# First attention's weights as one maximum and minimum read from PSUM, the keys' factor moved into the values

**Trace summary.** How to read it: one execution, slowest core, us unless ns; L and a number is a source line. 1 busy time by engine, 2 the same in 40 slices (tenths; PEclk the granted TensorE clock), 3 DMA queues, 4 the chain that set the end, 5 groups by cost and what they waited for, 6 DMA issues and landing times.

```text
span 141.4 us, 2708 instructions; the slowest of 8 cores (136.5 to 141.4 us)
## 1 busy us (share of the span) xinstructions
PE 123.3 (87%) x782; PEld 92.7 (66%) x782; DVE 121.4 (86%) x421; ACT 98.8 (70%) x235; POOL 60.6 (43%) x104
## 2 busy tenths in 40 slices
PE   6999996799999999999999999999976997793910
PEld 2577462799489849998799787795764654462410
DVE  6448989988999999999999688898999959979861
ACT  4017999979998999696245848587976969767000
POOL 1001084355008850950962686325438276800331
PEclk9968999599999999999999999999999689599595
DMA  4799960000000000000000000000000000010012
GB/s 141 163 292 247 301 206 13 0 2 0 0 5 0 2 0 0 2 5 0 0 5 0 0 5 0 0 0 5 0 0 0 0 5 2 0 37 0 0 37 74
DMA packets 4573, 5.47 MB, mean 39 GB/s; under 512 B 336, under 2 KB 3920, under 8 KB 4560
## 3 DMA queue, kind: packets, MB, share of 16 engines
q1 hardware_dynamic: 4560, 5.32, 13.4%
HBM read 4.79 MB, written 0.52 MB: 38 GB/s over the span
## 4 chain that ended last, share of the span: by engine, by line
DVE 41%; PE 35%; ACT 8%; issue 8%; POOL 5%; POOLq 1%; DVEq 0%; ACTq 0%
DVE Wt L973 14%; DVE zsum L995 10%; PE bank L595 7%; PE bank L512 6%; ACT Wt L716 6%; PE bank L622 3%; PE bank L498 3%; DVE x L1025 2%; PE bank L551 2%; PE bank L440 2%; DVE tanh L1049 2%; DVE gate L1042 2%; PE bank L470 2%; PE bank L524 2%; PE bank L423 1%
## 5 line engine op out<-in xcount | busy, mean ns | idle before, releaser
L716 ACT ACTIVATE Wt<-bank,nE,E 128x256 f32<-128x256 f32 x96 | 46.2, 590 | 1.4 <-PE bank L479 1.3
L973 DVE SCALAR_TENSOR_TENSOR Wt<-Wt,E,limit 128x256 f32<-128x256 f32 x96 | 44.3, 527 | 0.8 <-ACT Wt L716 0.7
L512 PE MATMUL bank<-G,Wt 128*128 128x129 f32 x256 | 32.4, 284 | 2.2 <-ACT Wt L716 2.0
L512 PEld LDWEIGHTS bank<-G,Wt 128*128 128x128 f32 x256 | 31.2, 200 | 3.6 <-ACT Wt L716 3.1
L995 DVE SCALAR_TENSOR_TENSOR zsum<-bank,rden,zsum 128x128 f32<-128x128 f32 x56 | 15.5, 343 | 0.3
L498 PE MATMUL bank<-Wp,xT 128*128 128x512 f32 x32 | 15.4, 598 | 0.3 <-ACT Wp L631 0.3
L595 PE MATMUL bank<-Wt,V 128*64 128x256 f32 x64 | 12.4, 556 | 2.0 <-DVE Wt L973 2.0
L595 PEld LDWEIGHTS bank<-Wt,V 128*64 128x64 f32 x64 | 6.6, 192 | 5.8 <-issue 2.6
L652 ACT COPY G<-bank 128x512 f32<-128x512 f32 x16 | 9.4, 636 | 0.1
L753 ACT ACTIVATE tanh<-bank 128x512 f32<-128x512 f32 x8 | 4.8, 597 | 6.1 <-PE bank L552 6.1
L1108 POOL TENSOR_SCALAR limit<-adjT 128x512 bf16<-128x512 f32 x3 | 2.0, 677 | 16.1 <-DMA adjT<-adjT 16.1
(11 more groups left out here) (146 smaller groups left out, 253.9 us busy)
## 6 DMA issues: line engine op xcount, KB each, us to landing
adjT<-adjT SPq DMA_DIRECT2D x4, 256.0 KB, 10.1
late_sb<-late SPq DMA_DIRECT2D x1, 833.0 KB, 12.7
rows_sb<-row_pack SPq DMA_DIRECT2D x1, 704.0 KB, 10.7
xT<-xT SPq DMA_DIRECT2D x4, 128.0 KB, 7.8
fpw_sb<-fpw SPq DMA_DIRECT2D x1, 512.0 KB, 7.0
x_in<-x SPq DMA_DIRECT2D x4, 128.0 KB, 11.1
out<-x SPq DMA_DIRECT2D x4, 128.0 KB, 1.8
fold_sb<-fold SPq DMA_DIRECT2D x1, 320.0 KB, 3.5
```

Source lines behind the costliest of these rows:

```text
L512: mm = pe.matmul(out_bank[:, k:k + GV], Wt[p][:, m, h, n * P:(n + 1) * P], G[p][:, m, h, :], start=m == 0, stop=m == NB - 1)
L716: last = nc.scalar.activation(weight_buffer[s][p][:, m, h, :], bank(g, f"spread{s}", c)[:, k * N:(k + 1) * N], ACT.Relu, scale=E[s][p][:, ...
L973: last = nc.vector.scalar_tensor_tensor(out=w, in0=w, scalar=E[s][p][:, m, 1, h:h + 1], in1=limit[g][:, m, :], op0=ALU.add, op1=ALU.min)
```

**Old kernel.**

| | us |
|---|---|
| median of 3 runs (lowest, highest) | 143.63 (143.12, 145.19) |
| the profiled execution's own time | 143.29 |
| its span on core 6, the slowest | 141.4 |
| spans of the 8 cores | 136.5 to 141.4 |
| busy in the span: TensorE / VectorE / ScalarE / GpSimd | 123.3 / 121.4 / 98.8 / 60.6 |
| chain that ended last, shares: VectorE / TensorE / ScalarE / GpSimd | 41% / 35% / 8% / 5% |

**Task.**

```python
feat_proj = (feats @ fc_w + fc_b).reshape(bs, n, HEADS, dim).transpose(0, 2, 1, 3)
q = feat_proj @ q_w + q_b
k = feat_proj @ k_w + k_b
logits = q + jnp.swapaxes(k, -1, -2)
masked = logits + (1.0 - adj_mat[:, None]) * NEG          # NEG = -1e9
masked = jax.nn.leaky_relu(masked, negative_slope=0.01)
attn = jax.nn.softmax(masked, axis=-1)
out = attn @ feat_proj
out = out.transpose(0, 2, 1, 3).reshape(bs, n, HEADS * dim)
out = out @ fp_w + fp_b + feats
return jax.nn.sigmoid(out)
# then: h = (1+eps)*x + adj@x;  relu(h@W1+b1)@W2+b2
#       silu(rmsnorm((eps*x + adj@x)@W1+b1))@W2+b2
#       an attention of 4 heads with slope 0.2, masked in the same way
```

**Change tried.** In the first attention the keys' second factor leaves the weights and multiplies the values, so a weight becomes min(max(R, ratio), limit): one VectorE instruction that reads the spread factors in PSUM; ScalarE's `edges` step is gone there. The values are copied out of PSUM with the key's factor as scale, one head at a time, and the factor stands in the column of the denominator. The keys' logits are turned (`turn_K0`) and clamped (`distances`) ahead of their exponentials (`factors`). Since the weight of a non-edge is no longer the same for all keys once it meets the values, nodes without any edge get the mean of the values through products of their own (`lone`, an extra product in `attend` for head 0, `keep` and a multiplication in `head_sum`). In both attentions the queries' factor stays f32 and TensorE reads the upper halves of its words as bf16; a split is two subtractions in place of four operations. The second attention keeps `edges`. All lists of steps and the filler products are new.

```diff
 def weights0(g, c):                                   # VectorE
+    dve.wait_ge(sig.spread_done[0], count("tensor", "spread0", g, c))
+    dve.wait_ge(sig.factors_ready[0], g + 1)
...
+            last = nc.vector.scalar_tensor_tensor(
+                out=Wt[p][:, m, h, :], in0=bank(g, "spread0", c)[:, k * N:(k + 1) * N],
+                scalar=ratio[p][:, m, h:h + 1], in1=limit[g][:, m, :], op0=ALU.max, op1=ALU.min)
 def distances(g):                                     # VectorE
+    nc.vector.tensor_scalar(near[p][:, :, :], turned, -NEAR, (1 - A0) / A0, ALU.max, ALU.mult)...
+    nc.vector.scalar_tensor_tensor(out=far[p][:, :, :], in0=turned, scalar=-FAR, in1=near[p][:, :, :],
+                                   op0=ALU.max, op1=ALU.add)...
 def split(g, s):                                      # VectorE; the same on GpSimd
-    nc.vector.tensor_tensor(rest1[s][:, :], R, parts[:, :], ALU.subtract)...
-    nc.vector.tensor_copy(part2[s][:, :], rest1[s][:, :])...
-    nc.vector.tensor_copy(parts[second, :], part2[s][second, :])...
-    nc.vector.tensor_tensor(parts[third, :], rest1[s][third, :], part2[s][third, :], ALU.subtract)...
+    nc.vector.tensor_tensor(two_parts, two_parts, upper_half(two_parts), ALU.subtract)...
+    nc.vector.tensor_tensor(low, low, upper_half(low), ALU.subtract)...
 def keep(g):                                          # VectorE
+    nc.vector.tensor_scalar(keep_rows[:, g, :], bank(g, "lone")[:, N + P:N + P + NB], 1.0, None, ALU.min)...
 def head_sum(g, group):                               # VectorE
+    nc.vector.tensor_tensor(others, others, keep_rows[:, g, :].unsqueeze(2).broadcast_to(...), ALU.mult)...
 def values(g, c):                                     # ScalarE
-    copy_out(..., G[g % 2][:, m, 4 * half:4 * half + 4, 0:P], bank(g, "values", c)..., sig.val_ready)
+    act.wait_ge(sig.factors_ready[0], g + 1)
+    for k in range(4):
+        h = 4 * half + k
+        last = nc.scalar.activation(G[p][:, m, h, 0:P], bank(g, "values", c)[:, k * P:(k + 1) * P],
+                                    ACT.Copy, scale=G[p][:, m, h, P:GV])
 def exponentials(g, s):                               # ScalarE
-    nc.scalar.activation(R_parts[s][p][:, :], logs[0:QROWS, :], ACT.Exp, scale=1.0 - slope[s])
-    nc.scalar.activation(row_RE[s][p][keys, 1, :], logs[keys, :], ACT.Exp, scale=slope[s])...
-    nc.scalar.activation(logs, logs, ACT.Exp, scale=exponent[s][:, 0:1])...
+    nc.scalar.activation(row_R[s][p][:, :], logs[s][p][0:QROWS, :], ACT.Exp, scale=1.0 - slope[s])...
 def factors(g, s):                                    # ScalarE, first attention
+    nc.scalar.activation(ratio[p][:, :, :], near[p][:, :, :], ACT.Exp, scale=-slope[0])
+    nc.scalar.activation(G[p][:, :, :, P], far[p][:, :, :], ACT.Exp, scale=slope[0])...
 def lone(g):                                          # TensorE
+    for m in range(NB):
+        pe.matmul(out_bank[0:1, 0:N], tiny[:, :], limit[g][:, m, :], ...)
+    for n in range(NB):
+        for m in range(NB):
+            pe.matmul(out_bank[:, N + P + n:N + P + n + 1], limit[g][:, m, n * P:(n + 1) * P], tiny[:, :], ...)
+    pe.matmul(out_bank[0:1, N:N + P], node_sum[:, g:g + 1], Wsum[:, :], ...)
 def attend(g, u):                                     # TensorE
+        if h == 0:
+            mm = pe.matmul(out_bank[:, 0:GV], alone[0:1, g, n * P:(n + 1) * P], mean_row[0:1, p, :],
+                           start=False, stop=True)
 def spread(g, s, c):                                  # TensorE
-                       R_parts[s][g % 2][:, :], start=True, stop=True)
+                       upper_half(row_R[s][g % 2][:, :]), start=True, stop=True)
 ORDER["tensor"], the start of the list
-    0:fold_qk 0:rows0 0:fold_qk3 0:fold_values/0 0:fold_values/1 1:rows0 0:values/2 0:values/1 0:turn_E0 0:values/0
-    0:values/3 0:spread0/0 0:fold_bias 2:rows0 1:values/0 0:spread0/2 0:spread0/1 0:spread0/3 1:values/3 1:values/1
-    3:rows0 1:values/2 1:turn_E0 0:attend/1 0:attend/0 0:attend/2 1:spread0/1 0:attend/3 1:spread0/3 1:spread0/0
+    0:fold_qk 0:fold_qk3 0:rows0 0:fold_values/1 0:fold_values/0 1:rows0 0:fold_bias 0:values/2 0:turn_K0
+    0:values/0 1:turn_K0 0:lone 0:values/1 0:spread0/0 1:values/0 0:spread0/1 0:spread0/2 0:spread0/3 0:values/3
+    1:values/2 1:lone 0:attend/0 1:spread0/0 1:spread0/1 0:attend/1 0:attend/2 0:attend/3 1:values/1 0:attend/5
+    0:attend/4 1:spread0/3 1:spread0/2 1:values/3 1:attend/0 1:attend/1 1:attend/2 1:attend/3 2:rows0 1:attend/4
 FILLERS
-    0:fold_qk=3 0:rows0=2 2:spread3/1=8
+    0:fold_qk=3 0:rows0=3 1:turn_out3=2
```

More of the change, by code:

```diff
@@ L32 @@
 CLAMP = 70.0
+NEAR, FAR = CLAMP / (1 - A0), (87.0 - CLAMP) / A0
 BIG = 2.0 ** 127
@@ L35 @@
 GV = P + 1
+TINY = 2.0 ** -120
 NBLOCKS = 2
@@ L64 @@
[L64 to L68, removed]
@@ new lines @@
+        3:spread0/0 2:attend/0 2:attend/1 1:hidden1 2:spread0/3 2:attend/3 3:spread0/2 1:project1 2:attend/2
+        3:spread0/1 3:values/1 3:lone 0:hidden2/1 0:hidden2/0 2:attend/4 3:values/3 2:attend/5 3:attend/1 3:spread0/3
+        3:attend/0 3:attend/3 0:turn_silu/0 3:attend/2 3:attend/5 3:attend/4 1:aggregate2 2:aggregate1 1:hidden2/0
+        0:turn_silu/1 2:hidden1 1:hidden2/1 2:project1 0:project2 1:turn_silu/0 3:aggregate1 2:aggregate2 1:turn_silu/1
+        0:turn_x3 2:hidden2/0 0:rows3 3:hidden1 2:hidden2/1 0:values3 0:turn_K3 3:project1 1:project2 0:spread3/0
@@ new lines @@
+        0:spread3/1 2:turn_silu/0 2:turn_silu/1 3:aggregate2 3:hidden2/0 3:hidden2/1 1:turn_x3 2:project2 1:rows3
+        0:attend3 3:turn_silu/0 1:values3 0:turn_out3 3:turn_silu/1 3:project2 1:turn_K3 2:turn_x3 1:spread3/0 2:rows3
+        1:spread3/1 2:values3 3:turn_x3 2:turn_K3 2:spread3/0 3:rows3 2:spread3/1 1:attend3 3:turn_K3 3:spread3/1
+        3:spread3/0 1:turn_out3 2:attend3 3:values3 2:turn_out3 3:attend3 3:turn_out3""",
+    scalar="""
+        0:sum_nodes 1:sum_nodes 0:value_weights/1 0:value_weights/0 2:sum_nodes 3:sum_nodes 0:exponentials0 0:factors0
+        0:values/0 0:values/2 0:lone 1:factors0 0:values/1 1:exponentials0 1:values/0 1:lone 0:values/3 0:bias_high
+        1:values/2 0:bias_middle 1:values/1 1:values/3 0:tanh0 0:norm/T 0:sum1 2:offsets0 0:relu1 1:tanh0
+        2:exponentials0 3:offsets0 2:factors0 2:values/0 2:lone 3:exponentials0 1:norm/T 2:values/2 2:values/3
+        2:values/1 3:factors0 3:values/2 3:values/0 1:sum1 0:sum2 1:relu1 0:squares/0 0:squares/1 3:values/1 3:lone
+        0:tanh2/0 3:values/3 2:tanh0 2:norm/T 0:tanh2/1 0:silu_T/0 1:sum2 2:sum1 1:squares/0 0:silu_T/1 3:tanh0 2:relu1
+        1:squares/1 1:tanh2/0 1:tanh2/1 3:norm/T 2:sum2 1:silu_T/1 0:x3_T 3:sum1 1:silu_T/0 2:squares/0 3:relu1
+        2:squares/1 0:exponentials3 0:values3 0:factors3 2:tanh2/0 2:tanh2/1 0:edges3/0 2:silu_T/0 3:sum2 0:edges3/1
+        2:silu_T/1 3:squares/0 3:squares/1 1:x3_T 3:tanh2/0 3:tanh2/1 0:out3_T 3:silu_T/0 1:values3 3:silu_T/1
+        1:exponentials3 1:factors3 2:x3_T 1:edges3/0 2:exponentials3 1:edges3/1 3:x3_T 2:factors3 2:edges3/0 2:values3
+        3:exponentials3 2:edges3/1 3:factors3 1:out3_T 3:edges3/0 3:edges3/1 3:values3 2:out3_T 3:out3_T""",
@@ new lines @@
+    vector="""
+        0:qk_weights 0:qk3_weights 0:bias_terms 0:kmax0 0:offsets0 1:kmax0 0:logits0 1:offsets0 0:distances0 1:logits0
+        0:split0 1:distances0 0:keep 0:bias0 0:weights0/0 0:weights0/1 0:weights0/2 1:keep 0:weights0/3 1:weights0/0
+        0:head_sum/0 1:weights0/1 0:head_sum/1 0:head_sum/2 1:weights0/2 0:moments/T 1:weights0/3 1:head_sum/0
+        1:head_sum/1 2:kmax0 1:head_sum/2 2:logits0 3:kmax0 1:residual0 0:bias1 2:distances0 1:moments/T 2:keep
+        0:residual1 3:logits0 0:moments/C 2:weights0/1 0:norm/C 3:distances0 2:weights0/0 2:weights0/2 3:weights0/0
+        2:head_sum/0 2:weights0/3 3:weights0/2 2:head_sum/1 1:residual1 1:moments/C 0:bias2 3:keep 3:weights0/1
+        0:gate/0 1:norm/C 2:head_sum/2 0:gate/1 0:silu/0 2:moments/T 1:bias2 3:weights0/3 3:head_sum/0 3:head_sum/1
+        0:silu/1 3:head_sum/2 1:gate/0 3:moments/T 2:residual1 1:gate/1 2:moments/C 1:silu/0 0:residual2 0:moments/D
+        2:norm/C 1:silu/1 0:norm/D 0:kmax3 0:offsets3 0:logits3 2:bias2 2:gate/0 3:bias1 2:gate/1 3:residual1
+        3:moments/C 2:silu/0 2:silu/1 3:norm/C 1:residual2 1:moments/D 0:weights3/0 1:norm/D 0:weights3/1 3:gate/1
+        3:gate/0 2:residual2 1:kmax3 3:silu/0 3:silu/1 1:offsets3 2:moments/D 1:logits3 0:normalise3 0:residual3
+        2:norm/D 3:residual2 0:moments/F 3:moments/D 2:kmax3 2:offsets3 2:logits3 3:norm/D 1:weights3/0 1:weights3/1
+        3:kmax3 3:offsets3 3:logits3 2:weights3/0 2:weights3/1 0:norm/F 1:normalise3 1:residual3 3:weights3/0
+        3:weights3/1 1:moments/F 2:normalise3 2:residual3 1:norm/F 2:moments/F 3:normalise3 3:residual3 3:moments/F
+        2:norm/F 3:norm/F""",
@@ L176, in __init__ @@
                                                             ("rows_done", "kmax_done", "offset_done"))
[L177 to L183, removed]
```

(177 more changed lines are left out.)

128 lines of the change are left out of this document (49 added, 79 removed).

**Forecast.** The prediction took VectorE as the mid-kernel bound, with TensorE and ScalarE close beside it. It summed 143.6 - 2 (start) - 2 (VectorE) + 1 (TensorE) to about 140.6, less 1 for the order: 139.6 us, range 135 to 144.5.

**Outcome.** Slower: a run takes 2.3% more time than it did.

| | before | after |
|---|---|---|
| median, us (lowest to highest) | 143.69 (143.12 to 145.19), 4 runs | 145.80 (145.02 to 146.41), 4 runs |
| ratio after / before, 95% interval | | 1.0234 (1.015 to 1.0318) |
| spans of the cores in the profiled execution, us | 136.5 to 141.4 | 142.0 to 144.6 |
| busy on the slowest core: TensorE / VectorE / ScalarE / GpSimd | 123.3 / 121.4 / 98.8 / 60.6 | 126.8 / 121.2 / 77.4 / 56.5 |

What follows compares the result with a forecast made beforehand.

Steps and rivals of the forecast that it cites:

- The failed step: Mid-kernel: VectorE has almost no gap and the largest chain share; TensorE, though full, pays perhaps 1 us of its added products.
- The size of TensorE's work: TensorE gains 16 records for lone nodes, 4.5 us at most, and some 3 us of small products.
- The way to slower that the prediction named: Mid-kernel: TensorE is the true limit, pays 7 us of new products in full, ends near 147 us; slower by over 2%: 0.12.
- the other half of that sentence: In the slower case near 147 us, PSUM banks stay held until VectorE has read them; no size of its own.
- ScalarE: right in its work: ScalarE loses 64 of 96 edge activations, about 31 us, and gains 64 scaled copies, some 10 us more than the plain copies.
- The gain forecast for it: At the start, one ScalarE step per pair of heads and longer factor splitting leave the first attention's way: 2 us.
- Weights from PSUM: VectorE's 64 passes from PSUM: no gain in bare cost, but stretching from 479 to 527 ns may go, 3 us.
- VectorE's net: VectorE gains 2 us: unstretched passes 3, shorter splits about 3, less about 4 for key distances, keep factors and their multiplications.
- The new order: Spreading graphs 0 and 1 ahead of 2 and 3 lets ScalarE's new slack fill a further 1 us.

**Why the prediction was wrong.**

The prediction was 139.6 us, faster; the kernel took 145.8. **The main cause is the work for nodes without edges, 6.4 us of it: with nothing done for them the changed kernel took 139.4 us, 2.8% under the kernel before, and with it 2.3% over.** TensorE pays first: it runs the first attention without a break, and the change adds products that take 8.9 us of it, by the chain of core 7.

- **The failed step: that VectorE bounds the middle, so that of TensorE's added products "perhaps 1 us" is paid.** They cost more than three times that. With only the products left out (all but four small ones per graph) the time fell by 3.25 us, and VectorE came to set much of the pace; with only VectorE's steps for nodes without edges left out it fell by 0.2, though the prediction had charged VectorE in full for them; with both out, and the small steps of ScalarE and GpSimd for the same nodes, by 6.4. This fits two engines that are both almost full: relief on the second is worth nothing until the first is relieved, and relief on the first is cut short by the second. From 26 to 76 us of core 7, TensorE / VectorE were busy 50.0 / 45.9 us in the changed kernel, 47.4 / 48.0 without the products, 50.0 / 44.3 without VectorE's steps, and 49.1 / 47.8 with nothing for these nodes.
- **How it could have been seen.** The page's chain was that of core 6, where VectorE closed the waits; on core 7 the same kernel's chain was TensorE from 24.55 to 67.98 us. TensorE was also busy for all of the 20 us from 40 to 60 us on core 6. The prediction said that TensorE was full and then charged it 1 us, with no row behind it.
- **The size of TensorE's work was somewhat too small.** It was put at up to 4.5 + 3 us; the products' own pieces of the chain are 8 x 0.41 + 4 x 0.80 = 6.5 us, and the product behind each of the 12 places comes 0.2 us late, 8.9 us in all. The way to slower that the prediction named, TensorE paying in full, near 147 us, is in the main the one that happened. That banks are held until VectorE has read them, the other half of that sentence, is not seen in the attention of the changed kernel: TensorE's chain has no such wait.
- **ScalarE: right in its work.** About 31 us out and 10 in were forecast; it went from 98.8 to 77.4 us. The gain forecast for it lay at the start: there the first attend begins at 22.8 us in place of 24.5 on core 7, 1.7 us for the 2 forecast. The new lists of steps have a part in this start, and no run parts the two.
- **Weights from PSUM: right.** No gain in the bare cost and no stretched ones was forecast, 527 to 479 ns; the 64 of the first attention averaged 518 ns before and 474 after, 64 x 44 ns = 2.8 us of VectorE for the 3. The Trainium skill's "SBUF — State Buffer", section "Who interferes with whom", states that a VectorE instruction with two SBUF inputs contends with a GpSimd instruction that reads SBUF, and one with at most one SBUF input outside the two-port modes does not. The trace agrees: 465 to 951 ns with two inputs in SBUF, 468 to 485 ns with one in PSUM; on core 6 of the kernel before all 13 of the 96 that took over 500 ns ran beside a GpSimd instruction.
- **VectorE's net: mis-sized.** A gain of 2 us was forecast; busy time went from 121.4 to 121.2 us. It did not matter, since VectorE was not first. Key distances (1.4 us), the keep factors (0.6) and their multiplications (2.8) cost 4.8 us for the 4 that were allowed, and two additions (`x1b`) that the new lists give to VectorE took 1.2 us more.
- **The new order, 1 us forecast, was not isolated.** The new arithmetic with nothing for nodes without edges, in an order close to the old one, took 172.3 us, as values then wait for the keys' factor. It does not say what the new order would be worth by itself.
- **The rest of the kernel: no part in the loss.** From the last attend product to the end 62.3 us passed before and 63.2 after on core 7; over all cores it was 61.1 to 65.1 before and 63.1 to 63.3 after. On the slowest core it fell, from 65.0 to 63.3 us, so the kernel lost less than the 5 us by which the attends end later there.

**What to carry to other kernels.**

Where two engines are both busy over nine tenths of a stretch, charge added work to each at its full price, and look at the chain of several cores before calling one of them the limit. Price the special case that a cheaper main path brings with it (here nodes without edges) as strictly as the main path: it was small in instructions and larger than the gain. When one limit is removed, expect the next one close behind: products of at least 5.8 us were taken away and 3.25 came back.

**What the runs showed of the hardware that was not expected.**

A product with one row costs TensorE more than one with 128. Among the attends of the changed kernel, a full product (two records) takes 0.22 us in the chain (eight records in 0.89). A one-row product of the same 129 columns takes 0.41, and the product behind it comes 0.20 late (eight records in 1.09), 0.61 in all. In the kernel before with one-row products added in pairs, a pair took 0.64 and the same 0.20 behind it, so the second adds 0.23: the excess of some 0.4 us lies at the change from full rows to one row and back. The weight load of one row took 182 ns against a median of 192 for 128 rows. The Trainium skill's "TensorE: Matmul & The Clock Gate", section "LDWEIGHTS (loading the stationary operand)", states that such a load goes by columns and not by rows; the trace agrees.

TensorE's clock: in the kernel before it was idle for 2.0 us ahead of the first attend, and from 26 to 30 us of core 7 the granted clock was 0.73, part of it at the 1.2 GHz level. With one-row products added to its attends the same idle time was followed by 0.57 from 26 to 38 us, where the kernel before had 0.91; over all cores it was 0.57 to 0.72 against 0.86 to 1.00. In the changed kernel there is no such idle time, and the one-row products ran at 1.00 from 26 to 76 us. What about the added products prolonged the half clock was not tried by itself.
